# The second half of a modulated sequence layer as one stage, group by group, with its rows prepared beside the convolution

### What is the reference?

```python
scores = where(vision_mask, Q @ K / sqrt(32), -inf)        # 4 heads, 120 keys
topv, topi = top_k(scores, 32)
attn = softmax(topv) scattered to topi; attn_mean = attn.mean(axis=heads)
c_t = (attn_mean @ V) * text_mask[..., None]
x = layernorm(x_text, g_norm_in, b_norm_in)
scale_in, shift_in = split(c_t @ W_film_in + b_film_in)
x = x * (1 + mod_gate * scale_in) + mod_gate * shift_in
y = s4d(x, ...)                                            # a causal convolution per channel
scale_out, shift_out = split(c_t @ W_film_out + b_film_out)
y = y * (1 + mod_gate * scale_out) + mod_gate * shift_out
xt = x_text + y
h = layernorm(xt, g_ffn, b_ffn)
h = gelu(h @ W1 + b1) @ W2 + b2                            # 128 -> 512 -> 128
xt = xt + h
return layernorm(xt, g_norm_out, b_norm_out)               # x = x + tanh(g) * this
```

### What was edited?

The five stages behind the convolution become one, `feed_forward`. At its step s the first product and the GELU of group s run, beside the second product of group s - 1, the turning of group s + 1, the modulation of two further groups (steps 0 to 6), the adding of group s - 1 with its statistics, and the last norm and residual of earlier groups. The square roots of both norms are taken in batches of groups. The norm's gain goes into the first weights and its offset, through one small product, into the bias; the gate goes into the last gain and offset. GpSimd makes these rows beside the convolution, and there it also adds the constant offsets to `nx_all` and `x_all`. All eleven small tables are loaded there. Samples, groups and precision stay the same. The loops over groups of the new stage are unrolled.

In the sparse attention the negated maximum moves from VectorE to ScalarE, the mask times the inverted sums moves from VectorE to GpSimd (all groups but the last), and ScalarE turns the found values into marks ahead of the sums instead of behind them.

In the diff below the bodies of the three removed functions are left out, as they stand above, and so are the new stage's arrays and signals. `f_ps` to `summed` are semaphores named by what they report.

```diff
 def head_attention(k, E, nk, weights, gate_col=None, clip=None):
...
         found = k.sig("tops_found", 1, G)
         searched = k.sig("all_marked", 1, G)
         ex = k.sig("exp_done", 1, G)
         summed = k.sig("probs_summed", 1, G)
-        inverted = k.sig("sums_inverted", 2, G)
+        inverted = k.sig("sums_inverted", 1, G)
+        factors = k.sig("scores_masked", 1, G)
+        negated = k.sig("max_clipped", 1, G)
         ones_in = k.sig("marks_in_sbuf", 1, G - 1)
         kept = k.sig("probs_kept", 1, G)
         scaled = k.sig("probs_scaled", 1, G)
@@ -2575,8 +2544,12 @@
                         pool.tensor_tensor(carry[:, 3 * g:3 * g + 1], k.cols[:, 0:1], k.cols[:, 0:1], ALU.mult)
                         pool.tensor_tensor(wk[:, b], wk[:, b], sm[:, :, :], ALU.mult).then_inc(kept.sem, 1)
                         pool.wait_ge(kept.sem, kept.upto(1, g))
-                        pool.wait_ge(inverted.sem, inverted.upto(2, g))
+                        pool.wait_ge(inverted.sem, inverted.upto(1, g))
                         pool.tensor_tensor(carry[:, 3 * g:3 * g + 1], k.cols[:, 0:1], k.cols[:, 0:1], ALU.mult)
+                        r2 = rec[:, b].rearrange("p (h t) -> p h t", h=H)
+                        pool.tensor_tensor(r2, r2, bc(tm[:, g * TG:(g + 1) * TG].unsqueeze(1), [P, H, TG]),
+                                           ALU.mult).then_inc(factors.sem, 1)
+                        pool.wait_ge(factors.sem, factors.upto(1, g))
                         pool.tensor_tensor(wk[:, b], wk[:, b], bc(rec[:, b].unsqueeze(2), [P, W, NK]),
                                            ALU.mult).then_inc(scaled.sem, 1)
                     pool.wait_ge(f_in.sem, f_in.upto(1, g))
@@ -2700,6 +2673,9 @@
                     b = g % 2
                     if g:
                         act.wait_ge(kept.sem, kept.upto(1, g - 1))
+                    act.wait_ge(chain.sem, chain.upto(1, g))
+                    act.mul(negmax[:, b, :], tops[:, b, :, 0], -1.0).then_inc(negated.sem, 1)
+                    act.wait_ge(negated.sem, negated.upto(1, g))
                     for h in range(H):
                         act.wait_ge(marked.sem, marked.upto(h + 1, g))
                         for t in range(TG):
@@ -2744,8 +2720,6 @@
                 act.activation(dummy[:, :], k.cols[:, 1:2], ACT.Exp).then_inc(table.sem, 1)
                 act.wait_ge(table.sem, table.upto(1))
                 for g in range(G):
-                    if g:
-                        marks(g - 1)
                     exps(g)
                     if g >= 2:
                         take_reversed(g - 2)
@@ -2755,6 +2729,8 @@
                         take_turned(g - 1)
                         take_v(g)
                         take_film(g - 1)
+                    if g < G - 1:
+                        marks(g)
                     sum_up(g)
                 take_reversed(G - 2)
                 take_turned(G - 1)
@@ -2790,10 +2766,6 @@
                     b = g % 2
                     dve.wait_ge(summed.sem, summed.upto(1, g))
                     dve.reciprocal(rec[:, b], sums[:, b]).then_inc(inverted.sem, 1)
-                    dve.wait_ge(inverted.sem, inverted.upto(1, g))
-                    r2 = rec[:, b].rearrange("p (h t) -> p h t", h=H)
-                    dve.tensor_tensor(r2, r2, bc(tm[:, g * TG:(g + 1) * TG].unsqueeze(1), [P, H, TG]),
-                                      ALU.mult).then_inc(inverted.sem, 1)
 
                 for g in range(G):
                     b = g % 2
@@ -2811,7 +2783,6 @@
                         else:
                             link(last, g)
                         if n == 0:
-                            link(dve.tensor_scalar(negmax[:, b, :], tops[:, b, :, 0], -1.0, None, ALU.mult), g)
                             if g >= 2:
                                 dve.wait_ge(t_ps.sem, t_ps.upto(1, g - 2))
                         dve.memset(pad[:, 8 * b + 2 * n + 1:8 * b + 2 * n + 2], 0.0)
@@ -2835,17 +2806,29 @@
                         dve.scalar_tensor_tensor(wk[:, b], wk[:, b], TAKEN, sm[:, :, :], ALU.is_equal,
                                                  ALU.mult).then_inc(kept.sem, 1)
                         invert(g)
+                        dve.wait_ge(inverted.sem, inverted.upto(1, g))
+                        r2 = rec[:, b].rearrange("p (h t) -> p h t", h=H)
+                        dve.tensor_tensor(r2, r2, bc(tm[:, g * TG:(g + 1) * TG].unsqueeze(1), [P, H, TG]),
+                                          ALU.mult).then_inc(factors.sem, 1)
                         dve.wait_ge(kept.sem, kept.upto(1, g))
-                        dve.wait_ge(inverted.sem, inverted.upto(2, g))
+                        dve.wait_ge(factors.sem, factors.upto(1, g))
                         dve.tensor_tensor(wk[:, b], wk[:, b], bc(rec[:, b].unsqueeze(2), [P, W, NK]),
                                           ALU.mult).then_inc(scaled.sem, 1)
                     link.end_round()
 
 
-def convolve(k, wide, conv_tensor):
+def feed_forward_arrays(k, ctx):
+    k.w1, k.w1_gain, k.w2 = (k.sb(n, [P, 4 * P], ctx=ctx) for n in ("ff_w1", "ff_w1_gain", "ff_w2"))
+    k.b1 = k.sb("ff_b1", [P, 8], ctx=ctx)
+    k.w_film = k.sb("ff_film", [P, 2 * P], ctx=ctx)
+    k.film_row = k.sb("ff_film_row", [P, 2 * P], ctx=ctx)
+    k.gain_out, k.row_out, k.b2 = (k.sb(n, [P, P], ctx=ctx) for n in ("ff_gain_out", "ff_row_out", "ff_b2"))
+    k.ffn_cols = k.sb("ff_cols", [P, 2], ctx=ctx)
+    k.mg = k.sb("ff_mg", [P, 1], ctx=ctx)
+def convolve(k, ww, wide, conv_tensor, gate):
 
 
     nc = k.nc
@@ -2853,10 +2836,15 @@
     NC = P // CC
     with ExitStack() as ctx:
         hk = k.sb("cv_h", [P, 2, CC, P], ctx=ctx)
+        carry = k.sb("cv_carry", [P, 1], ctx=ctx)
         loaded = [k.sig(f"taps_landed_{i}", 1, NC // 2) for i in range(2)]
+        NL = 11
+        weights = k.sig("dma_landed", NL)
         made = k.sig("turned", 1, NC)
         taken_a = k.sig("outs_taken_act", 1, NC)
         taken_d = k.sig("outs_taken_dve", 1, NC)
+        chain = k.sig("pool_step", 9)
         with nc.Block() as block:
             @block.sync
             def _(sp):
@@ -2865,6 +2853,39 @@
                         sp.wait_ge(made.sem, made.upto(1, c - 2))
                     src = bass.AP(conv_tensor, c * CC * 2 * P, [[1, P], [2 * P, CC], [1, P]])
                     sp.dma_start(hk[:, c % 2], src).then_inc(loaded[c % 2].sem, 16)
+                    if c == 1:
+                        for to, of in ((k.mg[:, :], ww["mod_gate"].partition_broadcast(P)), (k.w_film[:, :], ww["film_out"]),
+                                       (k.film_row[:, :], ww["b_film_out"].partition_broadcast(P)),
+                                       (k.gain_out[:, :], ww["g_norm_out"].partition_broadcast(P)),
+                                       (k.row_out[:, :], ww["b_norm_out"].partition_broadcast(P)),
+                                       (k.ffn_cols[:, 0:1], ww["g_ffn_ln"].rearrange("(p o) -> p o", o=1)),
+                                       (k.ffn_cols[:, 1:2], ww["b_ffn_ln"].rearrange("(p o) -> p o", o=1)),
+                                       (k.b1[:, :], ww["mlp_bcol"].rearrange("a p m -> p (a m)")),
+                                       (k.b2[:, :], ww["mlp_brow"].rearrange("a c -> (a c)").partition_broadcast(P)),
+                                       (k.w1[:, :], ww["mlp_w1"].rearrange("a p m -> p (a m)")),
+                                       (k.w2[:, :], ww["mlp_w2"].rearrange("a p m c -> p (a m c)"))):
+                            sp.dma_start(to, of).then_inc(weights.sem, 16)
+            @block.gpsimd
+            def _(pool):
+                link = Chain(pool, chain)
+                pool.wait_ge(weights.sem, weights.upto(NL))
+                pool.tensor_tensor(carry[:, :], k.cols[:, 0:1], k.cols[:, 0:1], ALU.mult)
+                link(pool.tensor_tensor(k.film_row[:, :], k.film_row[:, :], bc(k.mg[:, :], [P, 2 * P]), ALU.mult))
+                link(pool.tensor_tensor(k.film_row[:, 0:P], k.film_row[:, 0:P], k.ones[:, :], ALU.add))
+                link(pool.tensor_tensor(k.w_film[:, :], k.w_film[:, :], bc(k.mg[:, :], [P, 2 * P]), ALU.mult))
+                link(pool.tensor_tensor(k.gain_out[:, :], k.gain_out[:, :], bc(gate, [P, P]), ALU.mult))
+                link(pool.tensor_tensor(k.row_out[:, :], k.row_out[:, :], bc(gate, [P, P]), ALU.mult))
+                link(pool.tensor_tensor(k.w1_gain[:, :], k.w1[:, :], bc(k.ffn_cols[:, 0:1], [P, 4 * P]), ALU.mult))
+                for g in range(G):
+                    x = k.nx_all[:, g * TG:(g + 1) * TG, :]
+                    last = pool.tensor_tensor(x, x, bc(k.film_row[:, P:2 * P].unsqueeze(1), [P, TG, P]), ALU.add)
+                link(last)
+                for g in range(G):
+                    x = k.x_all[:, g * TG:(g + 1) * TG, :]
+                    last = pool.tensor_tensor(x, x, bc(k.row_out[:, :].unsqueeze(1), [P, TG, P]), ALU.add)
+                link(last)
```

(303 more changed lines are left out.)

103 lines of the change are left out of this document (removed).

### What did one profiled run look like?

One profiled execution on the slowest core, in us unless ns is written; L12 is line 12 of the kernel. 1 busy time (PEld: TensorE's weight loads), 2 busy tenths in 40 slices (PEclk: granted clock), 3 DMA queues, 4 the chain that ended last, 5 costly groups with the idle time before them and its releaser, 6 DMA issues. The chain is left out here.

```text
span 7695.9 us, 184897 instructions
## 1 busy us (share of the span) xinstructions
PE 6409.5 (83%) x72996; PEld 4332.5 (56%) x72996; DVE 5431.6 (71%) x12958; ACT 3653.4 (47%) x7743; POOL 1914.4 (25%) x3776
## 2 busy tenths in 40 slices
PE   1886799999999999996666458899996989999692
PEld 0453466666666666664445334577774667777471
DVE  6777577777777777777995448777777768777742
ACT  1333355555555555554443232366664456666320
POOL 0221233333333333331331310000000652000146
PEclk9888799999999999997676779899997999999796
DMA  1000000000000000000001000000001320000232
GB/s 41 2 2 2 18 2 2 2 2 3 2 2 2 2 2 3 2 2 4 1 1 46 4 1 4 12 1 1 1 1 45 78 68 18 1 1 1 65 95 83
DMA packets 92962, 121.33 MB, mean 16 GB/s; under 512 B 16308, under 2 KB 61752, under 8 KB 91800
## 3 DMA queue, kind: packets, MB, share of 16 engines
q1 hardware_dynamic: 74872, 74.60, 3.1%
q0 software_dynamic: 17280, 35.42, 2.0%
HBM read 71.31 MB, written 38.80 MB: 14 GB/s over the span
## 5 line engine op out<-in xcount | busy, mean ns | idle before, releaser
L823 DVE TENSOR_REDUCE ga_max<-ps 128x8 f32<-128x1024 f32 (+1 forms) x1152 | 1348.2, 1212 | 270.7 <-PE ps L621 254.2
L766 ACT ACTIVATE nx_all<-ps 128x1024 f32<-128x1024 f32 (+1 forms) x1152 | 1123.7, 1021 | 609.6 <-PE ps L654 603.3
L842 DVE TENSOR_TENSOR ga_turned<-ps,cols 128x512 bf16<-128x512 bf16 x576 | 398.3, 692 | 554.9 <-PE ps L628 554.9
L621 PE MATMUL ps<-ga_k,nx_all 32*128 32x128 f32 (+1 forms) x18432 | 692.3, 287 | 23.1 <-issue 22.1
L643 PE MATMUL ps<-nx_all,ga_k 32*128 32x512 f32 (+1 forms) x4608 | 666.0, 648 | 3.0 <-DVE ga_max L823 3.0
L548 POOL TENSOR_TENSOR nx_all<-ga_q,cols 128x512 f32<-128x512 f32 x576 | 587.3, 1041 | 297.2 <-ACT ga_q L773 297.2
L621 PEld LDWEIGHTS ps<-ga_k,nx_all 32*128 32x128 f32 x18432 | 585.2, 190 | 114.8 <-issue 68.3
L675 PE MATMUL ps<-nx_all,ga_v 128*18 128x128 f32 (+1 forms) x18432 | 635.2, 280 | 5.2 <-ACT nx_all L766 5.2
L760 ACT COPY ga_raw<-ps 128x256 f32<-128x256 f32 x576 | 214.7, 373 | 890.4 <-PE ps L683 886.5
L1189 DVE TENSOR_REDUCE wa_sums<-wa_p 128x4 f32<-128x480 f32 x512 | 332.4, 649 | 354.9 <-ACT wa_p L1131 354.9
L1131 ACT ACTIVATE wa_p<-ps,wa_max 128x120 f32<-128x120 f32 x2048 | 547.4, 395 | 2.8 <-DVE wa_max L1181 2.7
(11 more groups left out here) (470 smaller groups left out, 13261.4 us busy)
## 6 DMA issues: line engine op xcount, KB each, us to landing
answered_in_order<-nx_all SPq DMA_DIRECT2D x39, 256.0 KB, 2.0
cv_h<-conv_rows SPq DMA_DIRECT2D x8, 1024.0 KB, 5.6
kept_rows<-nx_all SPq DMA_DIRECT2D x2, 4096.0 KB, 17.4
answered<-nx_all SPq DMA_DIRECT2D x32, 256.0 KB, 2.0
answered_early<-nx_all SPq DMA_DIRECT2D x28, 256.0 KB, 2.5
wa_w<-in_a_w SPq DMA_DIRECT2D x2, 2048.0 KB
nxT_all<-in_m_w SPq DMA_DIRECT2D x2, 2048.0 KB, 19.2
out<-x_all SPq DMA_DIRECT2D x8, 512.0 KB, 3.2
```

The source lines that it names most:

```text
L621: mm = pe.matmul(k.ps[:, SS + rg, j * nk:(j + 1) * nk], qm[rows, e % 2, j, t * P:(t + 1) * P], k_sb[rows, e % 2, t * nk:(t + 1) * nk], sta ...
L766: act.activation(pT[0:nk, s % 2, 8 * half:8 * half + 8, :].rearrange("p h n -> p (h n)"), k.ps[0:nk, at:at + 2, :].rearrange("p a n -> p ( ...
L823: dve.tensor_reduce(negmax[:, s % 2, 8 * half:8 * half + 8].rearrange("p (a h) -> p a h", a=2), k.ps[:, SS + 2 * half:SS + 2 * half + 2, 0 ...
L842: dve.tensor_tensor(turned[:, s % 2, :, :], bc(k.ps[:, SO, 256:320].bitcast(BF).unsqueeze(1), [P, 4, P]), bc(k.cols[:, 8:12].unsqueeze(2), ...
```

### How fast was the old version?

| what | us |
|---|---|
| median of 3 runs | 7686.88 (7679.88 to 7689.89) |
| profiled execution: its own time, its span | 7697.77, 7695.9 |
| granted clock of TensorE, mean over the span | 0.91 |
| busy over the span: PE, DVE, ACT, POOL | 6409.5, 5431.6, 3653.4, 1914.4 |
| 3900 to 4000 us (sparse attention): PE, DVE, ACT, POOL busy of 100, granted clock | 63.60, 98.97, 44.84, 31.18, 0.70 |
| 4400 to 4500 us (the two products): the same | 100.00, 8.27, 28.88, 0.00, 1.00 |
| sum of the matmuls with the row of ones (L1440), 128 records | 30.9 |
| turning by TensorE (L438), sum of 64 records | 11.3 |
| POOL addition of 128x512 (L2971), one | 1.265 |

### What was expected?

PE was to pace the joined second half, DVE's and ScalarE's rounds the sparse attention. Savings of 60 + 158 - 2 = 216 us from 7687 gave 7471 us, range 7430 to 7520 us.

### Faster or slower?

The kernel now needs 3.2% less time.

| | us |
|---|---|
| the kernel before, median of 4 runs on this chip | 7688.39 |
| the changed kernel, median of 4 runs (range) | 7449.97 (7435.94 to 7456.65) |
| ratio, 95% interval | 0.968 [0.966, 0.970] |
| profiled execution after: its time, its span, granted clock | 7444.05, 7442.2, 0.921 |

The kernel became 238 us faster. The two profiled spans differ by 253.7 us, and the timelines cut this into parts (a span is the profiled time from the first to the last instruction). Up to the norm ahead of the sparse attention the changed trace is 11.4 us ahead (3538.05 against 3549.49 us at its first statistics), in code that the change leaves alone; this belongs to the pair of executions: in the eight traces of this case the point lies between 3535 and 3557 us.

The account below looks back on a forecast made before the run.

Parts of the forecast that it names:

- the second half: The stages behind the convolution, 373 us in five stages; joining them into one was to save 158 us.
- the sparse attention: Its 15 groups, at 30 us each where one took 34.1, were to save about 60 us.
- The stage takes 215 us: Second half as one stage paced by PE: 161 us of steps plus allowances of 8, 13 and 33 us.
- 161 us for 16 steps: New stage's steps on PE: about 12 us seven times, with modulation, and 8.6 us nine times.
- 21 us for collisions and switches: New stage: 8 us for collisions with DVE's work, 13 us for ScalarE's switches between root and GELU.
- 33 us for filling and tail: New stage: 33 us allowed for filling and for the tail.
- The step's products: New stage: expert's products without the all-ones product, about 1.6 us less than the old 9.45 us a group.
- A group of the sparse attention falls from 34.1 to 30 us, 60 us in all: Sparse attention: moving two DVE operations and reordering ScalarE gives 30 us a group, about 60 us over 15 groups.
- two loops of equal length: Sparse attention: ScalarE's round is as long as DVE's and also shrinks, as sums leave between search and marking.
- VectorE is freed of 4.6 us a group: Sparse attention: giving two small DVE operations that wait for POOL products to other engines frees DVE 4.6 us a group.
- the rows' preparation: POOL work beside the convolution: some 48 us inside a 63 us stage, of which 2 us may stick out.
- The strongest way to a slower kernel: PE at lower clock, new stage 386 us, DVE waiting 6 us a group for sums: 7715 us; slower given 0.02.

### Why was the prediction right, and which terms were mis-sized?

The prediction was 7471 us with 7430 to 7520 as its range; measured were 7449.97 us. The direction and the mechanism hold; the saving was put at 216 us and is 238. Two terms were mis-sized, and their errors go against each other: the second half saved 33 us more than forecast, the sparse attention some 9 us less. So the sum came nearer than its parts, and that is luck.

**The main cause is the second half as one stage.** In the traces it went from 372.8 us in five stages to 182.0 us in one, 190.8 of the 242 us that they put in the changed parts. With the old sparse attention put back, and the rest of the change kept, the kernel took 7510.31 us, 182 us less than the kernel before beside it. Before, the five stages kept different engines busy in turn: TensorE worked 198.5 us of the 372.8, and stood empty for 132 us in the two norms. After, it works 160 us of 182. With twice the modulation products the stage grew by 1.74 us for each, so it is TensorE's work that sets the early steps, and the work of the other engines runs beside it.

How the 191 us divide between less work and work side by side was tested by no run of its own; no kernel had the lighter work in five separate stages. An estimate from the busy times: TensorE's and VectorE's together fell from 368.9 to 275.9 us, which is 93 us less work. Those 275.9 us fit into 182.0 us only if at least 94 us of them run side by side; so the two shares are about equal. One part of the lighter work is measured: without the bias products by a row of ones alone, the five stages took 36 us less. The clock is a small part: the granted clock of the half rose from 0.77 to 0.94, but the longest of the five stages had 0.99 already, and the 45.5 us of TensorE's work in the modulation and the transpose, at 0.81 and 0.75, would be some 9 us shorter at the full clock, by estimate.

**"The stage takes 215 us" was 33 us too much.** The prediction added 161 us for 16 steps, 21 us for collisions and switches, and 33 us for filling and tail. Measured from TensorE's first product of the MLP (the two products with the GELU) to its last, the steps with all that slows them took 158.2 us in place of 182, and filling and tail 24 in place of 33:

- The step's products. The prediction took 1.6 us off the old step of 9.45 us for the four bias products by a row of ones. With them alone left out of the kernel before, the step fell to 7.01 us: they cost 2.44 us. Their busy sum, 30.9 us or 1.93 us a group, is not the price either: without them the products beside them became shorter too, by 0.18 us for each that went. That is 0.8 us a step, 13 us of the 24. The late steps without a batch of roots take 7.6 to 8.0 us where 8.6 was expected, and early ones 11.2 us on average where 12 was.
- 21 us for collisions of VectorE and for ScalarE's table switches. The early steps hardly wait for VectorE: TensorE was busy 49.6 of the 50 us from 4190 to 4240 us. With all roots left out, and 20.4 us less work on ScalarE, the stage became only 3.2 us shorter, as the table load ahead of a root lies mostly within a wait for VectorE's variances: in one batch 1.28 us of load and 1.37 of wait became 2.67 of wait. Something of this kind did come in the late steps: the nine of them took 8.9 us on average, and 8.6 us still without the roots; what holds the slower ones was not tested. The Trainium skill, "ScalarE: Activation LUTs", section "What ACT_TABLE_LOAD costs", gives about 2.66 us for a switch, 1283 ns of load and about 1380 ns of drain. The loads agree (1283 ns each, 17 of them in this stage), but a second part does not show in the trace: the copy ahead of the load ends at 4180.10 us and the load starts at 4180.11, and behind the other one, started at 4182.54, the GELU starts at 4183.84.
- Filling and tail, 33 us. TensorE's first product of the MLP starts at 4172.8 us, 15.7 us into the stage, and the last one ends at 4331.0, 8.1 us before its end: 24 us. The 33 us were an allowance without a row behind it.

**"A group of the sparse attention falls from 34.1 to 30 us, 60 us in all" was right in kind and somewhat high.** The rhythm, the time from one group to the next, is 30.7 us, and the stretch up to the end of the convolution became 51.4 us shorter, 48.7 us of it by the three edits (against a kernel with the old sparse attention and the rest of the change). The prediction named two loops of equal length, VectorE's and ScalarE's, and this is what the parts show. With only the two operations moved off VectorE, the stretch was 6.2 us shorter than with none of the edits, and VectorE idled 60.9 us for ScalarE's sums. With only ScalarE's order changed it was 11.3 us shorter; a GpSimd (POOL) product then held up the negated maximum on VectorE for 3.33 us a group. Together they gave 48.7 us. The sentence that VectorE is freed of 4.6 us a group was true of its busy time and not of the pace. The Trainium skill, "GPSIMD Engine Reference", section "1. Specifications", says that GpSimd's way to SBUF is shared with VectorE where a VectorE instruction has two SBUF inputs or is in a 2-port mode. The trace agrees: the mask product, with two inputs of 16 columns, lasted 3.54 us and ended with the POOL product of 4.23 us that ran beside it, and lasted 0.18 us in an execution in which that product started later.

**Nothing of the rows' preparation sticks out of the convolution.** It was expected to cost 2 us; it ended 3.2 us before the convolution did.

**The strongest way to a slower kernel did not come.** It needed the lower clock through the whole stage. The granted clock was 0.50 in the first 15 us of the stage, up to 4172 us; from 4180 to 4320 us it was 1.00, and TensorE was busy 14.7 us or more in each 20 us. Nor did VectorE wait 6 us a group for the later sums: its wait was 16.6 us in all.

### What carries over to other kernels?

Stages that keep different engines busy are worth joining: 372.8 us in five stages became 182.0 us, of which the busiest engine works 160. Count what work the joining makes superfluous apart from what it runs side by side. Where two loops are equally long, one edit brings little, and only both bring the sum; test them apart before one is called useless. Price work on the limiting engine by the change of the step when it is left out, not by its busy row. Switches and short waits of another engine are made up in the next step as long as the limiting engine is full; here they cost 0.2 us in the early steps and 3.0 us in the late ones, where TensorE had gaps.

### What did the runs show of the hardware that was not expected?

- A product by one row of ones, 1x128 by 128 columns in fp32, is not cheap: four of them cost 2.44 us at a granted clock of 1.00, against 1.74 us for four products of 128 rows by 256 columns. Of the 0.6 us for each, 0.42 us is its own time and 0.18 us is time by which its neighbours were longer.
- A long small operation on VectorE can be a disguised wait. The same 16-column product took 3.54 us in the kernel before and 0.18 us in a kernel with the same sparse attention and the new second half, with 4.50 us of idle time before the reciprocal ahead of it and the same rhythm of 34.13 us.
- A one-input operation of 16 columns on VectorE, the negated maximum, also lasted until a POOL product ended (3.33 us). In the kernel before, a search over the scores at 3800.22 us and the reciprocal of 16 columns at 3800.53 us ran beside such a product, from 3800.09 us on, at their usual 0.27 and 0.25 us.
